# Moving the activation quantisation and the output-norm statistics of a ternary-weight feed-forward stage from ScalarE to VectorE

**Trace summary.** One profiled execution on the slowest core, in us unless ns is written; L12 is line 12 of the kernel. 1 busy time (PEld: TensorE's weight loads), 2 busy tenths in 40 slices (PEclk: granted clock), 3 DMA queues, 4 the chain that ended last, 5 costly groups with the idle time before them and its releaser, 6 DMA issues. The chain is left out here.

```text
span 8245.8 us, 119821 instructions; the slowest of 8 cores (8221.9 to 8245.8 us)
## 1 busy us (share of the span) xinstructions
PE 5459.4 (66%) x34146; PEld 2954.0 (36%) x34578; DVE 3552.1 (43%) x8047; ACT 2741.3 (33%) x4290; POOL 92.1 (1%) x184
## 2 busy tenths in 40 slices
PE   3656566666655575556457778677687777776777
PEld 2333343343433343333323333333333333333333
DVE  4555554445454444455333333333343333333432
ACT  0222432225133332224323333433433333334333
POOL 1000000000000000000000000000000000000000
PEclk9666566665766666666578888888888888888988
DMA  3111111111111111111453223232232232222321
GB/s 100 37 49 44 41 27 37 41 39 53 36 43 39 35 32 30 41 44 57 119 155 95 66 83 91 61 91 80 69 94 71 78 95 62 87 86 63 92 77 62
DMA packets 450183, 536.23 MB, mean 65 GB/s; under 512 B 112672, under 2 KB 374816, under 8 KB 448544
## 3 DMA queue, kind: packets, MB, share of 16 engines
q1 hardware_dynamic: 407552, 427.86, 18.1%
q0 software_dynamic: 18432, 33.56, 2.8%
q10 hardware_dynamic: 23584, 67.12, 2.2%
HBM read 486.54 MB, written 75.50 MB: 68 GB/s over the span
## 5 line engine op out<-in xcount | busy, mean ns | idle before, releaser
L1361 PE MATMUL PA<-wd_sb,hqT 128*128 128x512 bf16 x4000 | 1049.5, 414 | 10.4 <-ACT hqT L71 7.1
L71 ACT ACTIVATE Asb<-PC,cm 128x512 bf16<-128x512 f32 x608 | 417.7, 687 | 1190.9 <-PE PC L663 1179.5
L1283 PE MATMUL PC<-I,uh 128*128 128x128 f16 x1024 | 111.5, 239 | 727.9 <-ACT hqT L71 649.5
L1361 PEld LDWEIGHTS PA<-wd_sb,hqT 128*128 128x128 bf16 x4096 | 417.4, 106 | 466.6 <-issue 128.9
L1158 PE MATMUL PE<-wgsl,xqT 128*128 128x512 bf16 x1984 | 523.7, 408 | 57.7 <-DMA wd_sb<-wdTd 40.0
L702 PE MATMUL PE<-Vt,Asb 128*128 128x65 bf16 x1920 | 180.7, 235 | 560.8 <-DVE Asb L71 555.9
L71 ACT ACTIVATE Asb<-PD,cm 128x512 bf16<-128x512 f32 x608 | 417.7, 687 | 252.5 <-PE PD L663 223.5
L1166 PE MATMUL PF<-wu_sb,xqT 128*128 128x512 bf16 x2016 | 494.2, 389 | 1.7
L71 DVE TENSOR_SCALAR d_sb<-d_sb,statsC 128x1024 bf16<-128x1024 bf16 x64 | 35.0, 546 | 1064.2 <-ACT statsC L71 1064.2
L1166 PE MATMUL PB<-wu_sb,xqT 128*128 128x512 bf16 x2016 | 482.1, 379 | 1.7
L1158 PE MATMUL PB<-wgsl,xqT 128*128 128x512 bf16 x1984 | 480.4, 379 | 3.4
(11 more groups left out here) (188 smaller groups left out, 8421.7 us busy)
## 6 DMA issues: line engine op xcount, KB each, us to landing
wgsl<-wgTd SPq DMA_DIRECT2D x256, 1024.0 KB, 7.1
wld<-wg SPq DMA_DIRECT2D x64, 512.0 KB, 4.5
wld<-wu SPq DMA_DIRECT2D x64, 512.0 KB, 4.4
wld<-wd SPq DMA_DIRECT2D x64, 512.0 KB, 4.5
y<-out_sb ACTq DMA_DIRECT2D x64, 512.0 KB, 2.6
xt<-x POOLq DMA_DIRECT2D x64, 256.0 KB, 3.6
xr<-x POOLq DMA_DIRECT2D x64, 256.0 KB, 4.0
x1d<-x1sl ACTq DMA_DIRECT2D x64, 256.0 KB, 2.0
```

The source lines that it names most:

```text
L71: instr = real(*a, **k)
L1283: last = self.e.matmul(ps[:, 128 * j:128 * (j + 1)], h.uh[:, 128 * icj:128 * (icj + 1)], h.I16[:], start=True, stop=True)
L1361: last = self.e.matmul(h.psum[pooldown][:, 512 * half:512 * (half + 1)], h.hqT[sl2][:, 128 * j:128 * (j + 1)], h.wd_sb[:, 1024 * icj + 512 ...
```

**Starting point.**

| | before |
|---|---|
| time, median of 2 runs | 8260.65 us (8247.04 to 8274.26) |
| the profiled execution: time; span of its slowest core | 8247.65 us; 8245.8 us |
| busy over the span: PE, DVE, ACT | 5459.4, 3552.1, 2741.3 us |
| busy in 6000 to 7000 us (phase B): PE, DVE, ACT | 745.53, 366.10, 372.42 us |
| granted TensorE clock in 6000 to 7000 us | 0.86 of full speed |

**Task.**

```python
x = x + _layernorm(attention(_layernorm(x)))          # window 256, 16 heads
x = x + _layernorm(ffn(_layernorm(x)))                # the change acts here

def _act_quant(x):                                     # per token
    scale = 127.0 / clip(max(abs(x), axis=-1), 1e-05)
    return clip(round(x * scale), -128, 127) / scale
def _bitlinear(x, w):
    return einsum('bsi,oi->bso', _act_quant(x), _weight_quant(w))   # weights -1, 0, 1
def ffn(x):                                            # 1024 -> 4096 -> 1024
    return _bitlinear(silu(_bitlinear(x, w_gate)) * _bitlinear(x, w_up), w_down)
```

**Patch.** Two pieces of phase B move from ACT to DVE: the scale and offset that make `uact` from `x1t` (two halves a tile), and the sum of squares, mean and variance of the output norm. DVE now works between ACT's eviction `d_sb` and ACT's logarithm, with a semaphore each way (`ePA`, `vDSq`). The buffer `junkS2` goes; `junkV`, which DVE already used, takes its place.

```diff
@@ b_quant_chain_b
-            if self.R == "s":
-                self.w("vBQs", self.t["vBQs"])
+            if self.R == "v":
                 if til > 2:
                     self.wcap(("uq", til - 2))
                 usl = (til - 1) % 2
                 c = slice(0, 512)
-                i_ = self.e.activation(h.uact[usl][:, c],
-                                       h.x1t[(sg % 2) * 2 + i][:, c],
-                                       AF.Identity, scale=st[:, 13:14],
-                                       bias=st[:, 14:15])
+                i_ = self.e.tensor_scalar(h.uact[usl][:, c],
+                                          h.x1t[(sg % 2) * 2 + i][:, c],
+                                          st[:, 13:14], st[:, 14:15],
+                                          ALU.mult, ALU.add)
                 self.inc(i_, "sU", 1)
...
@@ bdown_body
+            i_ = self.e.activation(h.d_sb[dsl][:], h.psum[pooldown][:],
+                                   AF.Identity, scale=st[:, 21:22],
+                                   bias=h.czero[:], accum_out=st[:, 22:23])
+            self.inc(i_, "e" + pooldown, 1)
+        kvs = self.tick("vDSq")
+        if self.R == "v":
+            self.w("ePA", keD)
+            v = self.e
+            v.scalar_tensor_tensor(h.junkV[:], h.d_sb[dsl][:], 1.0,
+                                   h.d_sb[dsl][:], ALU.mult, ALU.mult,
+                                   accum_out=st[:, 23:24])
+            v.tensor_scalar(st[:, 24:25], st[:, 22:23], 1.0 / H, None,
+                            ALU.mult)
+            v.tensor_scalar(st[:, 25:26], st[:, 23:24], 1.0 / H, None,
+                            ALU.mult)
+            v.tensor_tensor(st[:, 26:27], st[:, 24:25], st[:, 24:25],
+                            ALU.mult)
+            i_ = v.tensor_tensor(st[:, 26:27], st[:, 25:26], st[:, 26:27],
+                                 ALU.subtract)
+            self.inc(i_, "vDSq", 1)
+        ks3 = self.tick("sDR")
+        if self.R == "s":
+            self.w("vDSq", kvs)
             s = self.e
-            i_ = s.activation(h.d_sb[dsl][:], h.psum[pooldown][:],
-                              AF.Identity, scale=st[:, 21:22],
-                              bias=h.czero[:], accum_out=st[:, 22:23])
-            self.inc(i_, "e" + pooldown, 1)
-            s.activation(h.junkS2[:], h.d_sb[dsl][:], AF.Square,
-                         accum_out=st[:, 23:24])
-            s.activation(st[:, 24:25], st[:, 22:23], AF.Identity,
-                         scale=1.0 / H, bias=h.czero[:])
-            s.activation(st[:, 25:26], st[:, 23:24], AF.Identity,
-                         scale=1.0 / H, bias=h.czero[:])
-            s.activation(st[:, 26:27], st[:, 24:25], AF.Square,
-                         bias=h.czero[:])
-            s.activation(st[:, 26:27], st[:, 26:27], AF.Identity, scale=-1.0,
-                         bias=st[:, 25:26])
             s.activation(st[:, 27:28], st[:, 26:27], AF.Ln, bias=h.c_eps[:])
             i_ = s.activation(st[:, 28:29], st[:, 27:28], AF.Exp, scale=-0.5)
             self.inc(i_, "sDR", 1)
```

More of the change, by code:

```diff
@@ L1305, in bdown_body @@
         dsl = (ksd - 1) % 2
-        ks3 = self.tick("sDR")
         if self.R == "s":
@@ L1310, in bdown_body @@
                 self.w("vOut", ksd - 2)
-            s = self.e
-            i_ = s.activation(h.d_sb[dsl][:], h.psum[pooldown][:],
-                              AF.Identity, scale=st[:, 21:22],
-                              bias=h.czero[:], accum_out=st[:, 22:23])
-            self.inc(i_, "e" + pooldown, 1)
-            s.activation(h.junkS2[:], h.d_sb[dsl][:], AF.Square,
-                         accum_out=st[:, 23:24])
-            s.activation(st[:, 24:25], st[:, 22:23], AF.Identity,
-                         scale=1.0 / H, bias=h.czero[:])
-            s.activation(st[:, 25:26], st[:, 23:24], AF.Identity,
-                         scale=1.0 / H, bias=h.czero[:])
-            s.activation(st[:, 26:27], st[:, 24:25], AF.Square,
-                         bias=h.czero[:])
-            s.activation(st[:, 26:27], st[:, 26:27], AF.Identity, scale=-1.0,
-                         bias=st[:, 25:26])
+            i_ = self.e.activation(h.d_sb[dsl][:], h.psum[pooldown][:],
[3 more added lines that the diff above has]
+        kvs = self.tick("vDSq")
+        if self.R == "v":
+            self.w("ePA", keD)
[15 more added lines that the diff above has]
+            self.w("vDSq", kvs)
+            s = self.e
             s.activation(st[:, 27:28], st[:, 26:27], AF.Ln, bias=h.c_eps[:])
@@ L1527, in build_and_emit @@
     h.out_sb = [sbB(f"out_sb{i}", [128, 1024], F32) for i in range(2)]
-    h.junkS2 = sbB("junkS2", [128, 1024], BF16)
     h.hpart = [sbB(f"hpart{i}", [128, 8], F32) for i in range(SGT)]
```

**Estimate beforehand.** PE sets phase B's pace but idles twice a pair for a serial chain. Gaining 6.6 us plus 0.2 twice, about 6.9 us in each of 31 pairs, makes 214 us: from 8260.65 to 8047 us, range 8005 to 8092.

**Effect.** The edit saved 2.4% of the run time.

| | before | after |
|---|---|---|
| time, median | 8264.0 us (10 runs) | 8039.51 us (11 runs) |
| ratio after to before, 95% interval | | 0.9761 [0.9719, 0.9802] |
| profiled execution: time; span of its slowest core | 8247.65; 8245.8 us | 8033.05; 8031.2 us |
| one pair of tiles in phase B, from one first-tile `d_sb` to the next | 126.3 us | 119.5 us |

In some executions the cores of one die (0 to 3 or 4 to 7) or of both show a lower granted clock and take longer, whatever the kernel; the two medians include such runs, the ratio leaves out those that it lengthened clearly, and the spans under the experiments are of dies without it.

The account below looks back on a forecast made before the run.

Parts of the forecast that it names:

- the one term that failed: Output-norm statistics on DVE instead of ACT, on both of PE's waits in a pair: 2.9 us against 3.07, 0.2 us gained each.
- The main cause: Between a pair's tiles, ACT's `uact` work ahead of the second tile's `hqT` delays it for nothing; whole 6.6 us gained.
- The rival: Round trip to DVE on both PE waits costs 3.5 us more each; time stays about 8260 us; within 2%: 0.12.

**Why the prediction held, and the one term that failed.**

**The outcome.** The kernel became 2.4% faster because the second tile's `hqT` no longer stands behind the next pair's `uact` in ScalarE's ordered list. PE's idle time ended by `hqT` fell from 649.5 to 433.2 us, and the profiled span by 214.6 us. The prediction was 8047 us, the measured median 8039.51 us.

**The main cause was right: 6.6 us a pair for `uact`.** The prediction said that the time from ACT's last `rstd` exponential to the end of `uact` delays `hqT` for nothing, and that all of it would come back. From the table load ahead of the exponentials to `hqT` ACT needed 12.57 us before and 5.94 after (medians), 6.6 us less; of these only 3.4 us were `uact` itself, and in the rest ACT waited for VectorE's small operations. PE's wait between the tiles fell from 17.32 to 10.42 us and a pair from 126.3 to 119.5 us; over 31 pairs, 6.8 us make 211 us. With `uact` alone moved to VectorE the wait was 10.7 us and a pair 119.5 us. The proof that it's the place in the list and not the engine: with everything left on ScalarE and the four `uact` halves merely issued behind later `hqT`, the cores took 8020.3 us, against 8019.9 with the full change and 8230.9 before.

**That the size fits so well is partly luck.** The prediction took it that the time follows the wait microsecond for microsecond. It doesn't: in the seven kernels measured the median pair took either 126.3 or 119.5 us, and nothing between. With four small activations added on ScalarE in front of `hqT`, the wait was only 5.4 us shorter than before the change, not 6.9, and the pair still 6.8 us shorter. The one step that this kernel took happens to have about the size of the wait removed.

**The rival did not come.** The strongest way to no gain was that the round trip from ACT to DVE and back would cost 3.5 us more than estimated each time. From `d_sb` to the table load it took 3.88 us instead of the 4.16 us that ACT had taken alone in most pairs: 0.28 us less, where 0.2 was forecast. (Both figures behind the 0.2 were too high: for the statistics on ScalarE 3.07 us, read from a slower pair, where most took 2.78, and for those on VectorE 2.9, where they took 2.50.) DVE was idle there, as the prediction said. The Trainium skill, page "Trainium Architecture — The Big Picture", section "The five engines, in one table", says that ScalarE isn't for simple arithmetic and that VectorE is up to about 3 times faster per element. For `uact` the trace agrees in direction (0.41 us a half on VectorE, 0.81 on ScalarE); for the square sum it doesn't (1.23 us with 0.08 to read the sum on VectorE, 1.06 with 0.19 on ScalarE). Neither decided the time.

**The term that failed: 0.2 us twice a pair for the statistics.** The prediction counted 0.4 us in each pair, 12 us of its 214, as time gained. The waits did get shorter, by 0.2 to 0.3 us each, but the time did not follow: with the statistics alone on VectorE the cores took 8232.0 us and a pair 126.3 us, the same as before. What failed is the step from a shorter wait to a shorter time. PE runs at half speed for some microseconds after each wait, and that stretch grew by about what the waits lost: PE was busy for 96.0 us in a pair instead of 95.5. Four small activations added in front of `hqT` showed it from the other side: the wait grew by 1.55 us in each pair, 48 us in all by the prediction's way of counting, and the cores took 8023.6 us and a pair 119.5, with PE busy for 94.4 us instead of 95.9.

**What stays open.** Why PE's full speed comes sooner or later by just the change of the wait, so that a pair keeps one of two lengths, isn't shown. Nor is it shown at what wait between 12.0 and 17.3 us a pair goes from the longer length to the shorter; no kernel with a wait between them was run. That `uact` alone on VectorE gave 8033.4 us and not 8020, at the same length of a pair, rests on three dies and wasn't followed up; as the pairs are equally long, the difference should lie outside them.

**What to carry to other kernels.**

In an engine with an ordered list, look at what stands directly in front of the operation that a stalled engine waits for, and ask when each of those results is needed; work needed later can be issued later on the same engine, with no move to another. Judge such a change by the idle time ahead of the stalled engine's instruction (649.5 to 433.2 us here), not by the busy sums. Before counting a saving of a fraction of a microsecond in a loop, compare the length of a whole round: a shorter wait is gained only if the round gets shorter. And when a forecast of the time comes true, ask whether a wait of another length would have given the same time; here one 1.5 us longer did.

**What was not expected of the hardware.**

Rounds of different kernels have the same length though their waits differ: 126.3 us before and with both waits shorter by 0.2 to 0.3 us; 119.5 us with PE's wait between the tiles at 10.4, 10.7, 11.2 and 12.0 us. No kernel's median lay between the two. What makes up for the wait is the granted clock: in the 15.2 us at the start of the gate product its mean was 0.66 of full speed with the full change, and 0.78 with four small activations added elsewhere in the round. After each wait PE's matmuls of 512 columns took about 0.43 us, and 0.216 us once the clock was at the higher of its two levels, 2.4 GHz instead of 1.2.
